# A graph network's node tiles: four consecutive nodes on one partition in place of one

**Profile.** One profiled execution on the slowest core, in us unless ns is written; L12 is line 12 of the kernel. 1 busy time (PEld: TensorE's weight loads), 2 busy tenths in 40 slices (PEclk: granted clock), 3 DMA queues, 4 the chain that ended last, 5 costly groups with the idle time before them and its releaser, 6 DMA issues.

```text
span 2285.0 us, 40260 instructions
## 1 busy us (share of the span) xinstructions
PE 1624.0 (71%) x12236; PEld 1343.3 (59%) x12236; DVE 1604.0 (70%) x7023; ACT 1152.1 (50%) x2215; POOL 1366.0 (60%) x1420
## 2 busy tenths in 40 slices
PE   4666787777777547887885766564887876777765
PEld 3334454455445437877875765563887775777765
DVE  2677888888888744888875635534687876577775
ACT  4676777777776005565552221121555543555553
POOL 3023443442443567777755777777777776777773
PEclk9777887878788555666655555555555555555555
DMA  9999999999997121222211222222222222222221
GB/s 356 362 403 354 413 401 404 406 404 398 411 407 290 22 34 29 34 37 33 36 28 30 36 33 37 36 34 37 31 37 37 36 34 36 31 35 37 35 35 20
DMA packets 131921, 337.51 MB, mean 148 GB/s; under 512 B 76749, under 2 KB 76749, under 8 KB 98734
## 3 DMA queue, kind: packets, MB, share of 16 engines
q1 hardware_dynamic: 87552, 281.86, 31.7%
q0 software_dynamic: 43840, 48.49, 13.6%
q10 hardware_dynamic: 302, 4.55, 0.7%
HBM read 321.38 MB, written 13.40 MB: 147 GB/s over the span
## 4 chain that ended last, share of the span: by engine, by line
POOL 34%; DMA 24%; issue 16%; PE 15%; DVE 6%; ACT 5%; POOLq 0%; DVEq 0%; ACTq 0%; SPq 0%
DMA adjq<-adj 21%; POOL adjq L583 19%; POOL arena L583 15%; PE ps L815 8%; ACT arena L1034 2%; PE ps L659 2%; ACT arena L1063 2%; PE ps L756 1%; PE ps L673 1%; DMA table<-tab 1%; ACT arena L1046 1%; PE ps L795 1%; DMA adjq<-table,arena 1%; DMA arena<-table,arena 1%; PE ps L880 1%
## 5 line engine op out<-in xcount | busy, mean ns | idle before, releaser
L583 POOL DMA_INDIRECT arena<-table,arena x682 | 676.6, 992 | 633.2 <-DVE arena L1450 298.6
L583 POOL DMA_INDIRECT adjq<-table,arena x688 | 671.6, 976 | 251.3 <-issue 207.6
L1034 ACT ACTIVATE arena<-adjq 128x2048 bf16<-128x2048 int32 x256 | 488.9, 1910 | 199.6 <-DMA adjq<-adj 185.0
L815 PE MATMUL ps<-adjq,arena 128*128 128x66 f32 x1968 | 428.6, 420 | 139.1 <-ACT arena L1063 80.5
L815 PEld LDWEIGHTS ps<-adjq,arena 128*128 128x128 f32 x1968 | 420.6, 330 | 146.4 <-ACT arena L1063 85.5
L815 PE MATMUL ps<-arena 128*128 128x66 f32 x1836 | 338.6, 373 | 86.9 <-ACT arena L1063 43.5
L815 PEld LDWEIGHTS ps<-arena 128*128 128x128 f32 x1836 | 331.9, 285 | 93.8 <-ACT arena L1063 47.0
L1559 DVE TENSOR_SCALAR arena<-arena 128x128 bf16<-128x128 bf16 x1536 | 372.9, 277 | 3.6 <-issue 3.4
L1063 ACT ACTIVATE arena<-arena 128x128 f32<-128x128 bf16 x1152 | 341.7, 387 | 4.5
L756 PE MATMUL ps<-arena 128*128 128x512 bf16 (+2 forms) x1792 | 319.3, 349 | 0.0
L1046 ACT ACTIVATE arena<-ps 128x1024 bf16<-128x1024 bf16 (+1 forms) x150 | 140.1, 986 | 288.0 <-PE ps L880 285.4
(11 more groups left out here) (194 smaller groups left out, 2069.1 us busy)
## 6 DMA issues: line engine op xcount, KB each, us to landing
adjq<-adj SPq DMA_DIRECT2D x256, 1024.0 KB, 8.8
table<-tab SPq DMA_DIRECT2D x80, 138.0 KB, 3.4
adjq<-table,arena POOLq DMA_INDIRECT x688
arena<-table,arena POOLq DMA_INDIRECT x682
arena<-x_turned ACTq DMA_DIRECT2D x1, 2048.0 KB, 18.4
nodes<-x ACTq DMA_DIRECT2D x1, 2048.0 KB, 25.2
result<-nodes SPq DMA_DIRECT2D x16, 128.0 KB, 2.3
w<-weights ACTq DMA_DIRECT2D x1, 346.8 KB
```

Source lines behind the costliest of these rows:

```text
L583: pool.indirect_dma_start(feat_of(l, g, g % 4)[:, e, :], None, rows, bass.IndirectOffsetOnAxis(ap=idx[:, at:at + 1], axis=0)).then_inc(gat ...
L815: mm = pe.matmul(ps[:, 6, k * TC:(k + 1) * TC], row(j), edges(e), start=first, stop=last)
L1034: act.activation(ab[:, b, r * QC:(r + 1) * QC], adjq[:, r, :], ACT.Copy, accum_out=rs[:, bass.ds(t, 1), r]).then_inc(converted, 1)
```

**Old kernel.**

| | us |
|---|---|
| median of 3 runs | 2292.16 |
| fastest and slowest of them | 2284.58, 2292.63 |
| the profiled execution | 2286.8 |
| span of its profile | 2285.0 |

**Task.**

```python
x: (8192, 64) float32;  adj: (8192, 8192) int32, 0 or 1
def gat(h):                                   # layers 0, 1, 3, 4
    Wh = h @ W
    e = leaky_relu((Wh @ a1)[:, None] + (Wh @ a2)[None, :])
    att = softmax(where(adj > 0, e, -big), axis=1)
    return att @ Wh                           # then elu in layers 0, 1, 4
def mean(x):                                  # layer 2
    a = (adj == 1).astype(x.dtype)
    return concat([a @ x / a.sum(1, keepdims=True), x]) @ weight + bias
```

**Modification.** Tile k of group g held the nodes 512g + 128k + p on partition p; it now holds the nodes 512g + 4p + k. The four nodes of a partition lie one behind the other in DRAM, so a group's table store and result store are one contiguous piece for a partition (1,104 and 1,024 bytes) where they were four pieces of 276 and 256 bytes. The rows of an adjacency tile are now every fourth row of a group. The diagonal of a tile lies in every fourth column of a block of 512 columns, so `cut_diagonal` reads and writes with a stride of four elements, and the dense path's transposes and diagonals do as well. The inputs x and x turned are laid out on the host in the new order.

```diff
--- before.py
+++ after.py
@@ -144,7 +144,7 @@
 
 
 
-    adj_t = adj_in.rearrange("(t p) j -> t p j", p=P)
+    adj_rows = adj_in.rearrange("(g p k) j -> g k p j", p=P, k=UT)
     with ExitStack() as ctx:
         def sb(name, shape, dt):
             return ctx.enter_context(nc.sbuf_tensor(name, shape, dt))
@@ -469,24 +469,24 @@
         @block.sync
         def _(sp):
             def tiles_of(dram, g):
-                return dram.rearrange("(t p) c -> t p c", p=P)[bass.ds(g * UT, UT), :, :].rearrange("t p c -> p t c")
+                return dram.rearrange("(g p k) c -> g p (k c)", p=P, k=UT)[bass.ds(g, 1), :, :].rearrange("g p c -> p (g c)")
 
             def store_table(n, g):
 
                 sp.wait_ge(table_ready, g + (LAYER_OF[n] * NGR + 1))
-                sp.dma_start(tiles_of(tables[LAYER_OF[n] % 2], g), group_of(tab, g)).then_inc(stored_of(g)[0], 16)
+                sp.dma_start(tiles_of(tables[LAYER_OF[n] % 2], g), group_of(tab, g).rearrange("p k c -> p (k c)")).then_inc(stored_of(g)[0], 16)
 
             def store_result(g, path):
                 sp.wait_ge(nodes_ready, unit_no(6, g) + (path.nodes + 1 - NGR))
-                sp.dma_start(tiles_of(out, g), group_of(x, g)).then_inc(out_stored, 16)
+                sp.dma_start(tiles_of(out, g), group_of(x, g).rearrange("p k c -> p (k c)")).then_inc(out_stored, 16)
 
 
             def build_load(t, first, between=()):
                 for r in range(NQ):
                     if not first:
                         sp.wait_ge(converted, t * NQ + (r + 1 - NQ))
-                    sp.dma_start(adjq[:, r, :], adj_t[bass.ds(t, 1), :, r * QC:(r + 1) * QC].rearrange(
-                        "a p j -> p (a j)")).then_inc(conv_loaded[r], 16)
+                    sp.dma_start(adjq[:, r, :], adj_rows[t // UT, t % UT, :, r * QC:(r + 1) * QC]).then_inc(
+                        conv_loaded[r], 16)
                     if r < len(between):
                         store_table(0, between[r])
             build_load(0, True)
@@ -502,15 +502,17 @@
             dense = sp.value_load(flag[0:1, 0:1])
             with sp.If(dense):
                 for l in range(NL):
-                    def load(t, first):
+                    def load(g, k, first):
                         for h in range(NQ):
                             if not first:
-                                sp.wait_ge(adj_used, t * NQ + (l * NT * NQ + h + 1 - NQ))
-                            sp.dma_start(adjq[:, h, :], adj_t[bass.ds(t, 1), :, h * QC:(h + 1) * QC].rearrange(
+                                sp.wait_ge(adj_used, g * (UT * NQ) + (k * NQ + l * NT * NQ + h + 1 - NQ))
+                            sp.dma_start(adjq[:, h, :], adj_rows[bass.ds(g, 1), k, :, h * QC:(h + 1) * QC].rearrange(
                                 "a p j -> p (a j)")).then_inc(adj_loaded[h], 16)
-                    load(0, l == 0)
-                    with sp.Fori(1, NT) as t:
-                        load(t, False)
+                    for k in range(UT):
+                        load(0, k, l == 0 and k == 0)
+                    with sp.Fori(1, NGR) as g:
+                        for k in range(UT):
+                            load(g, k, False)
                 with sp.Fori(0, NGR) as g:
                     store_result(g, Dense)
             with sp.Else():
@@ -715,8 +717,7 @@
                         if not (first and g < 2):
                             pe.wait_ge(pt_copied, tb + (g - 1))
                         for k in range(TB):
-                            j = g * TB + k
-                            mm = pe.transpose(ps[:, g % 2, k * P:(k + 1) * P], s[:, b, j * P:(j + 1) * P], ident[:, :])
+                            mm = pe.transpose(ps[:, g % 2, k * P:(k + 1) * P], s[:, b, g * TB * P + k:(g + 1) * TB * P:TB], ident[:, :])
                         mm.then_inc(p_turned, 1)
 
                     def summed(g):
@@ -1237,7 +1238,7 @@
                         if not first:
                             dve.wait_ge(vb_summed, q + (base - 1))
                         for k in range(UT):
-                            d = dve.tensor_scalar(pt[:, b, k * P:(k + 1) * P], ident[:, :],
+                            d = dve.tensor_scalar(pt[:, b, k:UT * P:UT], ident[:, :],
                                                   tab[:, bass.ds(q * UT + k, 1), C:C + 1].rearrange(
                                                       "p a c -> p (a c)"), None, ALU.mult)
                         d.then_inc(diag_made, 1)
@@ -1300,7 +1301,7 @@
                 dve.wait_ge(converted, t * NQ + NQ)
                 if not (isinstance(t, int) and t == 0):
                     dve.wait_ge(diag_cut, t)
-                blk = ab[:, b, bass.ds(t * P, P)]
+                blk = ab[:, b, t // UT * UT * P + t % UT:(t // UT + 1) * UT * P:UT]
                 blink(dve.scalar_tensor_tensor(out=dtmp, in0=blk, scalar=1.0, in1=identb, op0=ALU.mult, op1=ALU.mult,
                                                accum_out=dg[:, bass.ds(t, 1)]))
                 dve.tensor_tensor(blk, blk, dtmp, ALU.subtract).then_inc(diag_cut, 1)
@@ -1837,8 +1838,8 @@
     from concourse.bass_utils import run_bass_kernel_spmd
 
     arrays = {
-        "x": np.ascontiguousarray(np.asarray(x).reshape(NT, P, C).transpose(1, 0, 2).reshape(P, NT * C)),
-        "x_turned": np.ascontiguousarray(np.asarray(x).T),
+        "x": np.ascontiguousarray(np.asarray(x).reshape(NGR, P, UT, C).transpose(1, 0, 2, 3).reshape(P, NT * C)),
+        "x_turned": np.ascontiguousarray(np.asarray(x).reshape(NGR, P, UT, C).transpose(3, 0, 2, 1).reshape(C, N)),
         "adj": np.ascontiguousarray(adj),
         "weights": packed(weights),
     }
```

**Effect.** The edit saved 0.91% of the run time.

| | us |
|---|---|
| changed kernel, median of 4 runs | 2267.81 (2266.06 to 2271.23) |
| kernel before, median of 4 runs | 2290.16 (2284.58 to 2292.63) |
| ratio | 0.9909, 95% interval 0.9896 to 0.9922 |
| span of the profile after | 2264.3 |

In a later comparison the changed kernel took 2269.5 us beside 2280.4 of the kernel before, a ratio of 0.9945 (0.9928 to 0.9962). The changed kernel's time was the same within 2 us; it is the kernel before that had been higher in the first comparison. The gain is thus told as 13 to 15 us that the traces account for, and 11 to 22 us by the medians of the two comparisons.

The account below looks back on a forecast made before the run. The prediction took the DMA engines as the limit until about 745 us, then GpSimd's gathers and the matmuls. Terms 7 + 2 + 1.5 - 1 made about 9.5 us less: 2283 us, between 2264 and 2300.

Parts of the forecast that it names:

- within 0.5%: Whole kernel: the changed time stays within 0.5% of the time before, chance 0.47.
- faster by over 0.5%: Whole kernel: the change makes it faster by more than 0.5%, chance 0.36.
- the DMA engines bound the stage in which the change acts: Adjacency streaming until about 745 us: DMA engines are the limit, moving 404 GB/s at a busy share of 1.01.
- a store gives back 0.27 us in the stream: Streaming stage: each table store falls from 0.62 to 0.35 us; some 27 stores give 7 us.
- The forecast's 2 us for this dip: From 50 to 200 us, 16 stores: 372 GB/s is 12 us short of 404; 2 us may come back.
- the layers behind the stream give 1.5 us: Four layer boundaries: the last store lands perhaps 0.4 us sooner, 1.5 us together.
- the strided diagonal block costs only about 1 us: VectorE's 64 instruction pairs: 13 us more at most, but VectorE waits on DMA, so 1 us for the last tile.
- adjacency rows 128 KB apart might read 3% slower: Adjacency loads, strongest way to slower: 745 us become 767, kernel about 2305 us; slower overall had chance 0.17.

**Why the direction was right and the size of the main term was not.**

The main cause is that a table store goes out in 128 pieces of 1,104 bytes and no longer in 512 of 276, inside the stage that the DMA engines limit. That takes 13.2 us off the stage. The forecast was 9.5 us less and 2283 us, with "within 0.5%" as the likeliest of the three cases and "faster by over 0.5%" at 0.36. The kernel took 2267.8 us beside 2290.2 of the kernel before, a ratio of 0.9909, and 2269.5 beside 2280.4 us, a ratio of 0.9945, in a second comparison. Both fall into the less likely case, and 2267.8 us lies in the range of 2264 to 2300 only because that was wide. Of the 15 us between 2283 and 2267.8, some 10 come from the starting point, 2292.2 us, which the kernel before did not show again (2284.4 and 2280.4 us later), and some 5 from a gain put too low.

**That the DMA engines bound the stage in which the change acts: right.** Until about 700 us they are busy at 1.01 and move what they can. Three profiles with 512 pieces a store issued their last adjacency load at 716.5 to 719.5 us (mean 717.7), four with 128 pieces at 702.7 to 705.4 us (mean 704.5). The difference, 13.2 us, is the gain of this stage, and it follows the stores alone. With only the stores put back, the changed kernel took 0.9996 (0.9986 to 1.0005) of the kernel before, and with only the stores changed, the kernel before took 0.9948 of itself (0.9931 to 0.9965). Those two kernels gather other nodes' rows than they should. Two that compute the right values agree: with the adjacency rows moved apart and the stores left in 512 pieces the last load came at 717.2 us, with the rows left as they were and the stores in 128 pieces at 705.3 us.

**That a store gives back 0.27 us in the stream: this is the term that was mis-sized.** The forecast took the time that the engines showed for a store in a nearly idle stage, 0.62 us, less the 0.35 us that its bytes need at 404 GB/s, and counted 27 stores. 25 stores go out ahead of the last load, so each gave back 13.2 / 25 = 0.53 us. The idle stage even showed less than forecast: the share of the stores' queue went from 2.7 to 1.9% of 1100 us for 48 stores, 0.18 us each, as the large pieces still took 0.44 us and not 0.35. What the forecast left out is that the small pieces also lengthen the packets of the loads that share the engines with them. The packet records of the traces, from 70 to 140 us, where no gather runs:

| pieces of a store | profiles | a store's packet, ns | a load's packet of 8 KB, mean ns | nine in ten load packets took at most, ns |
|---|---|---|---|---|
| 512 of 276 bytes | 3 | 19 | 347, 338, 336 | 420, 386, 389 |
| 256 of 552 bytes | 1 | 29 | 316 | 309 |
| 128 of 1,104 bytes | 4 | 49 | 313, 316, 315, 315 | 309 in all four |

The median load packet is 309 ns in all eight profiles; with 276-byte pieces a part of them takes much longer. Over the whole stream the load packets took 662.1 us of all 16 engines with 512 pieces (mean of three) and 653.9 with 128 (mean of four), 8.2 us or 0.33 us a store. The stores' own packets give 512 x 19 / 16 = 0.61 us less 128 x 49 / 16 = 0.39 us, another 0.22 us. That makes 0.55 us, beside the measured 0.53.

The windows say the same in GB/s: while the 16 stores of layer 0 go out, from 50 to 150 us, the kernel before moved 381 and the changed one 417, which is 9 us at 404 GB/s, 0.56 us a store. The forecast's 2 us for this dip were a guess at the right thing. The dip couldn't have been read off the kernel before alone, though. Against its own 404 GB/s the 381 are 5.7 us or 0.36 us a store. The 12 us of the forecast came from a window to 200 us, and from 140 to 200 us every kernel moved only 359 to 375 GB/s, though hardly a store goes out there.

**What a piece costs.** The stores' own packets took 19, 29 and 49 ns, which is about 9 ns for a piece and 10 ns for every 276 bytes, and between 900 and 2000 us, where the engines are mostly idle, they took the same within 2 ns. The Trainium skill, "DMA: Bandwidth & Descriptors", section "Why small descriptors are slow (HBM only)", names a fixed overhead of each packet and each descriptor, and the direction agrees with these traces. The longer load packets don't follow the number of pieces: they are there with 276 bytes (336 to 347 ns) and nearly gone with 552 (316 ns beside 313 to 316). The Trainium skill, "DMA: Bandwidth & Descriptors", section "Specifications", gives 512 bytes as the smallest transfer at line rate, and a read-modify-write below it. The trace agrees in that 552-byte pieces moved 418 GB/s from 70 to 140 us, close to the 423 of 1,104-byte pieces and far from the 386 of 276-byte ones. The rest of the way is what the stores' own packets give: 256 x 29 / 16 = 0.46 us for a store and not 0.39, 1.8 us for 25 stores, which is 14% of 13.2 us. That is one profile, and the time of that kernel, 0.9957 (0.9943 to 0.9971), can't be told from the 0.9948 of pieces of 1,104 bytes. Where between 276 and 552 bytes the load packets begin to suffer, and by what mechanism small writes lengthen the reads, no run shows. That kernel's last load came at 710.7 us, between 704.5 and 717.7, but nearly half of this delay arose from 150 to 250 us, where no table store goes out, and that stays unexplained.

**That the layers behind the stream give 1.5 us: not shown.** From the last adjacency load to the end the profiles with 512 pieces took 1565.5, 1567.8 and 1563.3 us, mean 1565.5, and those with 128 took 1559.8, 1564.5, 1564.0 and 1567.4, mean 1563.9. The 1.6 us between the means is smaller than the scatter of either set, so it is consistent with the forecast and no more. The median store of this stage lands in 2.0 to 2.2 us and not in 3.0 to 3.4, and the four waits of GpSimd on a table store took 40.7 us together in the mean and not 42.8. The first pair of profiles alone shows 5.7 us here, which is a low execution of the one kernel.

**That the strided diagonal block costs only about 1 us: nothing was seen, which fits.** The subtraction went from 225 to 447 ns, 14 us of VectorE over 64 tiles, and the product with the identity stayed at 291. Yet the changed kernel with only its stores put back, which has this stride, took 0.9996 of the kernel before's time, and the interval still leaves room for 1 us. The doubling agrees with the Trainium skill, "VectorE: DVE Perf Modes", section "What auto-detection actually checks": the faster mode of a two-tensor operation on 16-bit data wants step 1.

**That adjacency rows 128 KB apart might read 3% slower: it did not happen.** With that alone changed the kernel took 1.0002 (0.9992 to 1.0012) of the time before, and with rows 32 KB apart and contiguous stores 2267.0 us, beside 2269.5 for the changed kernel.

**What stays open.** 13.2 and 1.6 us make 14.8. The second comparison gave 10.9 us by its medians, the contiguous stores alone 10.6, the kernel with near rows and contiguous stores 13.4, but the first comparison 22.3. The changed kernel took 2267.8 and 2269.5 us in the two; the kernel before took 2290.2 (4 runs), 2284.4 (14) and 2280.4 (13). So about 7 us of the first result seem to belong to that set of executions of the kernel before and not to anything in the change; why it was slower there isn't known.

**What to carry to other kernels.**

In a stage that the DMA engines limit, don't price a store in small pieces by its own busy time alone: here 138 KB in 512 pieces instead of 128 cost 0.22 us more in its own packets and 0.33 us in those of the loads beside it. Look at the time of the other transfers' packets, or at the GB/s of the windows in which such stores go out, beside the same windows of a kernel without them. An assignment of rows to partitions is free to choose where it only permutes work, and consecutive rows on one partition turn four pieces into one; the strided access that it brought elsewhere cost nothing here, on an engine that waits for the loads.

**What the runs showed of the hardware that was not expected.**

- A 276-byte piece took three times as much from a saturated stream as its queue's busy share says: 13.2 us x 16 engines / (25 stores x 384 pieces fewer) = 22 ns of an engine for a piece, against 0.18 us x 16 / 384 = 7.5 ns in the stage at 34 GB/s.
- The rest of it stands in the loads' packets: 8 KB took 336 to 347 ns in the mean while stores in 276-byte pieces went out, and 313 to 316 ns while stores in pieces of 552 or 1,104 bytes did, with a median of 309 ns in every case.
- The bf16 subtraction on 128 x 128 elements took 447 ns with a stride of four elements and 225 ns without; the two-tensor product with a scalar and a sum took 291 to 292 ns either way.
